# Mixing pass of a graph attention layer: written out, weighing split by tiles between VectorE and ScalarE, sums two groups behind

### What is the reference?

```python
out = jax.ops.segment_sum(alpha[:, :, None] * v[src], dst, num_segments=N)
out = out.reshape(N, heads * d)
return out + x @ wskip + bskip
```

### What was edited?

The four engines' loops are written out in Python. VectorE weighs tiles 0 and 1 of each group; ScalarE weighs tiles 2 and 3, with one activation for each head of each tile (64 columns, the weight as a scale for each partition), before it copies the weights. ScalarE now waits for the group's rows to land. VectorE adds group n - 2 after it has weighed group n, across the bounds of bodies, and its comparisons wait for the products of the body before that read the same half of the matrices.

```diff
         landed = [f.sem(f"landed{i}") for i in range(NQ)]
-        (sel_ready, copied, weighted, tile_done, added, passed_act, passed_sp) = (f.sem(n) for n in (
-            "sel_ready", "copied", "weighted", "tile_done", "added", "passed_act", "passed_sp"))
+        sel_ready, weighed_act, weighed_dve, tile_done, added = (f.sem(n) for n in (
+            "sel_ready", "weighed_act", "weighed_dve", "tile_done", "added"))
+        bodies, half = T // BODY, QUAD // 2
 
         @block.sync
         def _(sp):
-            with sp.Fori(0, T // BODY, 1) as it:
-                for i in range(NQ):
-                    hold(sp, tile_done, it * BODY + (i + 1) * QUAD, passed_sp)
-                    sp.dma_start(rows[:, i * QUAD:(i + 1) * QUAD, 0:C],
-                                 edge_v[bass.ds(it * NQ + i, 1)].rearrange("o p j c -> p (o j) c")).then_inc(landed[i], 16)
-
-        def weights_of(it, i):
-            return by_tile(weights)[:, bass.ds(it * BODY + i * QUAD, QUAD), :]
+            for n in range(T // QUAD):
+                i = n % NQ
+                if n >= NQ:
+                    sp.wait_ge(tile_done, (n - NQ + 1) * QUAD)
+                sp.dma_start(rows[:, i * QUAD:(i + 1) * QUAD, 0:C], edge_v[n]).then_inc(landed[i], 16)
 
         @block.vector
         def _(dve):
-            dve.sem_inc(added, 8)
-
             def weigh(it, i):
                 dve.wait_ge(landed[i], it * 16 + 16)
-                v = rows[:, i * QUAD:(i + 1) * QUAD, 0:C].rearrange("p j (h d) -> p j h d", h=HEADS)
-                dve.tensor_tensor(v, v, weights_of(it, i).unsqueeze(3).to_broadcast([P, QUAD, HEADS, HD]),
-                                  ALU.mult).then_inc(weighted, 1)
+                mine = slice(i * QUAD, i * QUAD + half)
+                v = rows[:, mine, 0:C].rearrange("p j (h d) -> p j h d", h=HEADS)
+                at = it * BODY + i * QUAD
+                dve.tensor_tensor(v, v, by_tile(weights)[:, at:at + half, :].unsqueeze(3).to_broadcast([P, half, HEADS, HD]),
+                                  ALU.mult).then_inc(weighed_dve, 1)
 
             def add(it, i):
-                add_tiles(nc, dve, o, accs, width, lambda j: bank[j % 8], it, i * QUAD, QUAD,
-                          tile_done, BODY, added, 8)
-
-            with dve.Fori(0, T // BODY, 1) as it:
+                _, regs = nc.values_load_multi_w_load_instructions(
+                    o.block[0:1, it * BODY + i * QUAD:it * BODY + (i + 1) * QUAD], engines=(DVE_ENGINE,),
+                    min_val=0, max_val=NB - 1,
+                    skip_runtime_bounds_check_because="counts of blocks that start at or before a tile, less one")
+                for j in range(QUAD):
+                    tile = it * BODY + i * QUAD + j
+                    dve.wait_ge(tile_done, tile + 1)
+                    if tile >= 2:
+                        dve.wait_ge(added, tile - 1)
+                    to = accs[j % 2][:, bass.ds(regs[j] * width, width)]
+                    dve.tensor_tensor(to, bank[tile % 8][:, 0:width], to, ALU.add).then_inc(added, 1)
+
+            for it in range(bodies):
                 for s in range(2):
-                    select_matrix(dve, k, o, sel, it, s).then_inc(sel_ready, 1)
-                weigh(it, 0)
-                for i in range(1, NQ):
+                    if it > 0:
+                        dve.wait_ge(tile_done, (it - 1) * BODY + (s + 1) * HALF)
+                    first = it * BODY + s * HALF
+                    dve.tensor_tensor(sel[:, s * HALF:(s + 1) * HALF], repeat(k.iota_t[:, 0:P], [P, HALF, P]),
+                                      spread(o.low[:, first:first + HALF], [P, HALF, P]), ALU.is_equal).then_inc(sel_ready, 1)
+                for i in range(NQ):
                     weigh(it, i)
-                    add(it, i - 1)
-                add(it, NQ - 1)
+                    if i >= 2:
+                        add(it, i - 2)
+                    elif it > 0:
+                        add(it - 1, i + 2)
+            for i in range(2, NQ):
+                add(bodies - 1, i)
 
         @block.scalar
         def _(act):
-            with act.Fori(0, T // BODY, 1) as it:
-                for i in range(NQ):
-                    hold(act, tile_done, it * BODY + (i + 1) * QUAD, passed_act)
-                    act.copy(rows[:, i * QUAD:(i + 1) * QUAD, C:width], weights_of(it, i)).then_inc(copied, 1)
+            for n in range(T // QUAD):
+                i = n % NQ
+                act.wait_ge(landed[i], n // NQ * 16 + 16)
+                for j in range(half, QUAD):
+                    tile, row = n * QUAD + j, i * QUAD + j
+                    for h in range(HEADS):
+                        v = rows[:, row, h * HD:(h + 1) * HD]
+                        act.activation(v, v, ACT.Copy, scale=by_tile(weights)[:, tile, h:h + 1])
+                act.copy(rows[:, i * QUAD:(i + 1) * QUAD, C:width], by_tile(weights)[:, n * QUAD:(n + 1) * QUAD, :])\
+                   .then_inc(weighed_act, 1)
 
         @block.tensor
         def _(pe):
-            pe.sem_inc(tile_done, BODY)
-            with pe.Fori(0, T // BODY, 1) as it:
-                for i in range(NQ):
-                    if i % 2 == 0:
-                        pe.wait_ge(sel_ready, it * 2 + i // 2 + 1)
-                    pe.wait_ge(copied, it * NQ + i + 1)
-                    pe.wait_ge(weighted, it * NQ + i + 1)
-                    for j in range(i * QUAD, (i + 1) * QUAD):
-                        pe.wait_ge(added, it * BODY + j + 1)
-                        pe.matmul(bank[j % 8][:, 0:width], sel[:, j], rows[:, j], start=True, stop=True)\
-                          .then_inc(tile_done, 1)
+            for n in range(T // QUAD):
+                i = n % NQ
+                if i % 2 == 0:
+                    pe.wait_ge(sel_ready, n // 2 + 1)
+                pe.wait_ge(weighed_act, n + 1)
+                pe.wait_ge(weighed_dve, n + 1)
+                for j in range(i * QUAD, (i + 1) * QUAD):
+                    tile = n // NQ * BODY + j
+                    if tile >= 8:
+                        pe.wait_ge(added, tile - 7)
+                    pe.matmul(bank[tile % 8][:, 0:width], sel[:, j], rows[:, j], start=True, stop=True).then_inc(tile_done, 1)
```

### What did one profiled run look like?

How to read it: one execution, slowest core, us unless ns; L and a number is a source line. 1 busy time by engine, 2 the same in 40 slices (tenths; PEclk the granted TensorE clock), 3 DMA queues, 4 the chain that set the end, 5 groups by cost and what they waited for, 6 DMA issues and landing times. The chain is left out here.

```text
span 4023.4 us, 49496 instructions
## 1 busy us (share of the span) xinstructions
PE 2705.3 (67%) x14091; PEld 2162.3 (54%) x14092; DVE 2495.7 (62%) x5390; ACT 929.9 (23%) x1604; POOL 1746.5 (43%) x1669
## 2 busy tenths in 40 slices
PE   6987690942497686897787778666556166663478
PEld 6975690521384575683577677344444144442166
DVE  7789995996125256343355555455555688887842
ACT  1330350800262343460011110011111000001054
POOL 0778876776774210000377776177777000000000
PEclk9996555555699888898756655877777588886789
DMA  0010001002840131451211113499999244430033
GB/s 20 1 33 0 1 1 39 3 2 77 287 141 6 60 107 53 101 123 65 101 51 51 51 51 46 134 306 306 307 306 300 68 143 138 137 104 6 0 129 115
DMA packets 320496, 399.07 MB, mean 99 GB/s; under 512 B 141024, under 2 KB 269173, under 8 KB 320256
## 3 DMA queue, kind: packets, MB, share of 16 engines
q1 hardware_dynamic: 247376, 258.33, 20.1%
q0 software_dynamic: 72720, 138.03, 12.4%
q10 hardware_dynamic: 288, 1.38, 0.1%
HBM read 271.96 MB, written 104.37 MB: 94 GB/s over the span
## 5 line engine op out<-in xcount | busy, mean ns | idle before, releaser
L943 POOL DMA_INDIRECT l_a_rows<-table_r,l2r_index x416 | 408.3, 981 | 661.0 <-PEq L1525 534.5
L1272 PE MATMUL l_a_sum<-l_a_parts,l_a_count 128*128 128x512 f32 x2500 | 587.4, 398 | 159.2 <-ACT l_a_count L1240 146.3
L1272 PEld LDWEIGHTS l_a_sum<-l_a_parts,l_a_count 128*128 128x128 f32 x2500 | 481.6, 193 | 265.1 <-issue 148.8
L524 POOL DMA_INDIRECT pair_records<-pair_record,slot_p x400 | 453.1, 1133 | 227.1 <-issue 120.8
L943 POOL DMA_INDIRECT l_sc_rows<-table_kv,dst_columns x416 | 407.3, 979 | 215.5 <-issue 116.7
L524 POOL DMA_INDIRECT dst_records<-dst_columns,slot_d x400 | 403.3, 1008 | 197.7 <-issue 121.4
L1240 ACT CAST l_a_count<-l_a_slab 128x640 fp32r<-128x640 uint16 x500 | 360.9, 728 | 260.7 <-PE l_a_sum L1272 193.2
L1843 PE MATMUL l_mix_sum<-l_mix_rows,l_mix_sel 128*128 128x260 f32 x832 | 253.8, 468 | 152.0 <-DVE l_mix_rows L1809 144.5
L885 PE MATMUL l_w_prod<-l_w_w,l_w_rows_t 128*128 128x512 f32 (+2 forms) x800 | 288.8, 505 | 68.1 <-DVE l_w_z L920 46.7
L1216 POOL MEMSET l_kept<- 128x6400 f32 x1 | 5.4, 5438 | 716.1 <-DVE l_a_parts L1283 716.1
L1843 PEld LDWEIGHTS l_mix_sum<-l_mix_rows,l_mix_sel 128*128 128x128 f32 x832 | 190.1, 236 | 215.7 <-issue 179.4
(11 more groups left out here) (406 smaller groups left out, 5420.5 us busy)
## 6 DMA issues: line engine op xcount, KB each, us to landing
l_a_slab<-adj_dram SPq DMA_DIRECT2D x75, 800.0 KB, 4.4
edge_v<-l_sc_rows SPq DMA_DIRECT2D x104, 512.0 KB, 5.6
l_mix_rows<-edge_v SPq DMA_DIRECT2D x104, 512.0 KB, 4.7
adj_dram<-adj SPq DMA_DIRECT2D x5, 4000.0 KB, 34.5
table_r<-l2d_xw SPq DMA_DIRECT2D x5, 2560.0 KB, 7.8
l_a_rows<-table_r,l2r_index POOLq DMA_INDIRECT x416, 2.5
l_sc_rows<-table_kv,dst_columns POOLq DMA_INDIRECT x416, 4.6
pair_records<-pair_record,slot_p POOLq DMA_INDIRECT x400
```

The costliest lines, as they stand in the source:

```text
L524: pool.indirect_dma_start(self.records, bass.IndirectOffsetOnAxis(ap=self.slot_i[:, t:t + 1], axis=0), self.record[:, t], None).then_inc(s ...
L943: pool.indirect_dma_start(rows[:, t % BODY, 0:width], None, table, bass.IndirectOffsetOnAxis(ap=index[:, t:t + 1], axis=0))\
L1272: last = pe.matmul(bank[j % banks][:, 0:2 * C], count[:, n % CH, b], parts[:, at:at + 2 * C], start=(c == 0 and b == 0), stop=(c == chunks ...
```

### How fast was the old version?

| | |
|---|---|
| median of 3 runs | 4028.46 us (4024.23 to 4030.31) |
| profiled execution | 4025.08 us, span 4023.4 us |
| granted TensorE clock over the span | 0.742 |
| PE busy over the span | 2705.3 us (67%) |
| DVE busy over the span | 2495.7 us (62%) |
| ACT busy over the span | 929.9 us (23%) |
| mixing pass | 3210.3 to about 3601 us |
| load of a group's rows, issue to landing | 512 KB, 4.7 us |

### What happened to the run time?

New time over old: 0.9711, so faster.

The changed kernel takes 3910.05 us (median of 4 runs, 3908.03 to 3912.2), against 4026.35 us before (4023.54 to 4030.31): a ratio of 0.9711, 95% interval 0.9699 to 0.9723, or 116 us less. The profiled execution has a span of 3910.5 us. The mixing pass begins at 3210.1 us (3210.3 before) and its last sum ends at 3486.0 us instead of 3600.7. The pass is 114.5 us shorter and the whole span of the two profiled executions 112.9 us, so the gain lies in the pass.

The account below looks back on a forecast made before the run. VectorE was taken to bound the mixing pass: 10.3 us of work plus 0.8 us, 11.1 us a body instead of 15.0, saves 26 x (15.0 - 11.1) = 101 us; less a few, 3932 us, between 3908 and 3968.

Parts of the forecast that it names:

- What bounds the pass: Mixing pass, 3210 to 3601 us: VectorE sets its 15.0 us a body; the rest is mostly sums waiting for TensorE.
- VectorE's body: Mixing pass: 2.3 us for two comparisons, 4 x 0.65 weighing, 16 x 0.34 sums, 10.3 us; 11.1 with allowance.
- The 0.8 us: Added to each mixing body on VectorE for the second comparison's wait for TensorE's last group and register loads before sums.
- the start and the end of the pass: Edges of the mixing pass: a few us taken back from the 101 us saving.
- ScalarE keeps up: Mixing body on ScalarE: 32 scaled activations of 64 columns at 0.25 us plus four copies of 0.2 us, 8.9 us.
- had it cost their 0.6 us: Small scaled activations nearly as dear as 512-column ones: ScalarE 20 us a body, kernel near 4160 us; chance of slower 0.04.
- The row buffers' round trip: Mixing pass: transfer 4.7 us, ScalarE's 2.3 and TensorE's 2.0, about 9.5 us with signals, just below VectorE's body.
- TensorE: Mixing pass: 2.02 us for a group at its better pace, 8.1 us a body, so it must keep up with VectorE.
- two groups behind: VectorE's sums in the mixing pass lag the weighing by two groups, so their TensorE waits should vanish.

### Why was the prediction right, and what it sized wrong?

The main cause: VectorE set the pass before and sets it after, and its body of 16 tiles shrank from 14.9 to 10.2 us on average (undisturbed ones from 14.62 to 10.16). Two things did it together. ScalarE took half the weighing, 55 us of VectorE's sequence by the distances from start to start. And the sums of a body's last group moved past the next body's comparisons and first weighing, so that VectorE's 53.8 us of waits put down to TensorE became 6.3. The kernel before took 4027.0 us in the same series. With all weighing put back on VectorE the changed kernel took 3963.0 us; with its sums ordered as before it took 3993.1 us; with neither part, only the loops written out, 4017.2 us; with both, 3910.05.

The forecast was 3932 us, between 3908 and 3968, so the measured time lies just inside the fast end of the range. What was forecast to set the pass, and why it would get shorter, came out; one term of the sum was sized well off.

- **What bounds the pass.** The prediction named VectorE, and its waits for a TensorE that returns slowly at the start of a body. The traces agree: VectorE was busy for 187.75 of 220 us before and for 217.87 after, and of the waits before, some 43 us stand at the sums of a body's first group. The other 10 us, one wait a body between two groups of sums, were by the trace of VectorE's queue its own register work, and not TensorE.
- **VectorE's body.** It was summed as 10.3 us of work plus 0.8 us for the wait of the second comparison and for register loads, 11.1 us. The work came to 10.0 us. The 0.8 us was the mis-sized term. The pair of comparisons takes 2.49 us where an undisturbed pair takes 2.35, so their wait is 0.14 us a body (three longer ones, in the second and third bodies and once later, add 3.9 us in all). A register load of 0.34 us stands ahead of each group of sums, but it passes while VectorE still works, and no gap shows. 26 bodies of 0.66 us are 17 us and the smaller work gives some 7 us more; against that, the start and the end of the pass cost about 10 us where about 5 had been taken back. The balance is the miss: from its own starting time the forecast took 96 us off, and the pass lost 114.5. The 0.8 us was an allowance for things that no row had priced, and set too high.
- **ScalarE keeps up.** A scaled activation of 64 columns was estimated at 0.25 us from ones of 512 columns; had it cost their 0.6 us, ScalarE would have set the pass. Eight take 2.02 us and one alone 0.33, so they start (2.02 - 0.33) / 7 = 0.24 us apart. With its copy a group takes 2.03 us from start to start when nothing holds it, 8.1 us a body, under VectorE's 10.16 (8.9 had been forecast). The Trainium skill (ScalarE: Activation LUTs, section "What ACT_TABLE_LOAD costs") gives an activation with immediate operands 186 ns + 0.833 ns a column, some 93 ns more for each per-partition operand, and an overlap of about 93 ns between neighbours. By that rule 64 columns with one such operand are estimated at 332 ns, 239 ns apart; the trace agrees, with a median of 332 ns and 0.24 us.
- **The row buffers' round trip.** It was put at 9.5 us, just under VectorE's body. VectorE waited for rows for 3.7 us in the whole pass, three times, all in the first body. ScalarE waited 66.3 us for rows, and that was slack: TensorE's waits for ScalarE come to 0.7 us.
- **TensorE.** It was given 8.1 us a body and took 7.82, in one piece, at a granted clock of 0.99, which is its level of 2.4 GHz; before, the clock over the same stretch was 0.83, a mixture of both levels. The clock isn't a cause of its own. With all weighing on VectorE and the sums late it was 0.89, and VectorE was still busy for 218.36 of 220 us. It matters only where sums follow TensorE tile by tile: with the sums ordered as before, behind an idle time of 3.85 us, the clock was 0.50 (1.2 GHz) and the sums came 0.87 us apart, where undisturbed ones are 0.335 apart.
- **What the prediction did not separate.** It took the two parts as a sum. They help each other: with only the weighing split, 24 us were gained over the written-out kernel; with only the sums moved, 54; with both, 107. A lighter VectorE that still adds within the body arrives earlier at TensorE's first tile and waits 1.15 us where the written-out kernel waits 0.47. The prediction also took "two groups behind" as what ends the waits; with the sums one group behind but crossing the bodies' bounds the kernel took 3908.4 us, the same within the noise.

### What carries over to other kernels?

When one engine both prepares the input of another and consumes its output, first look at the bounds of the loop body: a tail of consuming work before the next preparation starves the partner, and taking load off the busy engine then turns partly into a wait (here 24 us were left of some 54). Move the tail across the bound first, then shift load, and price both by distances from start to start in a dense stretch, since a wait also costs the overlap of two instructions, 0.09 us here. One step of lag can be enough; try the smallest before adding more.

### What did the runs show that was not expected?

Writing out the loops was worth 10 us, 0.37 us a body, though VectorE's loop branch was expected to cost about 0.13 us. The other 0.25 us lay in the distance between two groups of sums that follow each other directly, 0.80 us in the loop and 0.55 us written out, where sums of one group are 0.335 us apart.

The trace of before puts that gap down to TensorE, and there it misleads. The changed kernel's very last groups of sums follow each other directly as well. They are 0.55 us apart, at 3484.05 and 3484.60 us, though TensorE had no product left to give:

```profile
3475.86 7.82 PE L1863 MATMUL l_mix_sum<-l_mix_rows,l_mix_sel 128*128 128x260 f32 x32 [2.35 <-DVE l_acc L1820]
...
3484.05 0.42 DVE L1820 TENSOR_TENSOR l_acc_odd<-l_mix_sum,l_acc_odd 128x260 f32 x1
3484.60 0.43 DVE L1820 TENSOR_TENSOR l_acc<-l_mix_sum,l_acc 128x260 f32 x1
```

What lies in the gap is the register work of VectorE's queue. Each group of sums begins with one load of its four block numbers into registers, 0.34 us in every kernel (the median of 104 loads is 343 ns before and 342 ns written out). Where two groups of sums touch, it starts with the last sum of the first group, and the next sum starts only after it. In the loop an arithmetic operation of 0.04 us for the address stands ahead of the load and another for the wait's value behind it; the written-out code has both as constants. These register operations are the difference that the traces show inside the gap. No kernel was run that leaves them out alone, so how the 0.25 us divides among them is open.
